# Masked x hats of a deformable convolution broadcast by way of memory instead of by matmul

**Profile.** How to read it: one execution, slowest core, us unless ns; L and a number is a source line. 1 busy time by engine, 2 the same in 40 slices (tenths; PEclk the granted TensorE clock), 3 DMA queues, 4 the chain that set the end, 5 groups by cost and what they waited for, 6 DMA issues and landing times.

```text
span 264.1 us, 4933 instructions
## 1 busy us (share of the span) xinstructions
PE 211.4 (80%) x1632; PEld 96.2 (36%) x1632; DVE 165.8 (63%) x298; ACT 131.6 (50%) x266; POOL 90.1 (34%) x97
## 2 busy tenths in 40 slices
PE   3599889699898989898999636295989899967740
PEld 1243345345454535454544202123524332322310
DVE  4545468679797978888898557042395861355250
ACT  2605577575776768585853373143203634235410
POOL 7500588279495959495870020000000000000000
PEclk9997799979999999999999985566865955976595
DMA  7052100101201010100000000000000000000010
GB/s 251 6 128 80 35 20 27 38 9 27 65 16 45 2 44 4 38 9 0 2 0 2 1 1 18 5 1 25 0 0 0 0 0 0 0 0 13 0 62 9
DMA packets 4530, 6.50 MB, mean 25 GB/s; under 512 B 974, under 2 KB 3696, under 8 KB 4501
## 3 DMA queue, kind: packets, MB, share of 16 engines
q1 hardware_dynamic: 3893, 5.32, 6.5%
q10 hardware_dynamic: 608, 0.82, 1.0%
HBM read 4.03 MB, written 0.82 MB: 18 GB/s over the span
## 4 chain that ended last, share of the span: by engine, by line
PE 66%; DVE 11%; issue 7%; ACT 7%; DVEq 3%; DMA 3%; SPq 0%; ACTq 0%
PE EX L669 14%; PE HY L656 11%; PE EX L645 5%; PE EX L818 4%; PE EX L608 3%; DVE WT L1205 3%; PE EX L635 3%; PE HY L831 3%; PE HY L889 2%; PE HY L883 2%; PE HY L575 2%; PE EX L621 2%; PE HY L839 2%; PE HY L797 2%; PE EX L883 1%
## 5 line engine op out<-in xcount | busy, mean ns | idle before, releaser
L1205 DVE TENSOR_TENSOR WT<-HY,HX 110x520 f32<-110x520 f32 (+2 forms) x144 | 82.4, 623 | 21.3 <-PE HY L656 16.3
L669 PE MATMUL EX<-WT,ZT 110*32 110x260 f32 (+3 forms) x576 | 45.8, 364 | 0.4 <-DVE WT L1205 0.4
L997 ACT ACTIVATE HX<-EX 110x400 f32<-110x400 f32 x72 | 35.8, 497 | 16.8 <-PE EX L645 14.6
L656 PE MATMUL HY<-YP,const_f 128*110 128x260 f16 (+3 forms) x288 | 41.2, 266 | 0.3 <-DVE WT L1205 0.3
L399 POOL TENSOR_TENSOR XQ<-CH,MK 64x400 f16<-64x400 f32 x23 | 23.7, 1032 | 41.4 <-ACT CH L970 40.4
L656 PEld LDWEIGHTS HY<-YP,const_f 128*110 128x110 f16 x288 | 31.3, 130 | 13.3 <-issue 10.8
L401 POOL TENSOR_TENSOR CH<-CH,MK 64x400 f32<-64x400 f32 x23 | 25.6, 1115 | 1.8
L645 PE MATMUL EX<-XQ,const_f 128*110 128x400 f16 x72 | 24.5, 341 | 0.5 <-ACT HX L997 0.3
L403 POOL TENSOR_TENSOR XQ<-CH,XQ 64x400 f16<-64x400 f32 x23 | 23.5, 1020 | 1.8
L1095 ACT ACTIVATE PT<-EX 100x800 f32<-100x800 f32 x16 | 12.5, 834 | 14.3 <-PE EX L821 14.3
L635 PE MATMUL EX<-WH,XI 128*110 128x288 f16 x32 | 10.9, 342 | 7.9 <-ACT CH L965 7.2
(11 more groups left out here) (185 smaller groups left out, 280.2 us busy)
## 6 DMA issues: line engine op xcount, KB each, us to landing
MK<-mask_scratch SPq DMA_DIRECT2D x7, 281.2 KB
XI<-XPHL SPq DMA_DIRECT2D x12, 60.5 KB, 2.2
const_f<-in_const_f SPq DMA_DIRECT2D x1, 640.5 KB, 5.4
X<-in_x SPq DMA_DIRECT2D x2, 200.0 KB, 3.7
mask_scratch<-MSK SPq DMA_DIRECT2D x2, 200.0 KB, 2.0
out<-H SPq DMA_DIRECT2D x2, 200.0 KB, 2.0
W<-in_w_conv ACTq DMA_DIRECT2D x1, 288.0 KB, 4.3
const_f<-in_const_f ACTq DMA_DIRECT2D x1, 274.0 KB, 3.5
```

The source lines that it names most:

```text
L656: last = nc.tensor.matmul(HY[0:PIX, 2 * pair + bank, at:at + rows * WW], sel_y[:, at_sel:at_sel + PIX], YP[m % 2][:, g, lo * WW:(lo + rows ...
L669: last = nc.tensor.matmul(acc[O * j:O * (j + 1), lo * WW:(lo + rows) * WW], ZT[m % 2][:, j, O * t:O * (t + 1)], WT[k % 3][:, bank, at:at + ...
L997: nc.scalar.activation(HX[t % XAHEAD][:, :], hxp[0:PIX, 0:HW], ACT.Copy).then_inc(s.hx_done, 1)
L1205: last = nc.vector.tensor_tensor(WT[k % 3][:, :, at:at + rows * WW], HY[0:PIX, 2 * pair:2 * pair + 2, at:at + rows * WW], windows(HX[t % X ...
```

**Starting point.**

| what | value |
|---|---|
| measured time | 266.73 us, median of 3 runs (264.69 to 270.56) |
| profiled execution | 265.95 us, its span 264.1 us |
| TensorE matmul busy | 211.4 us (80%) |
| VectorE busy | 165.8 us (63%) |
| ScalarE busy | 131.6 us (50%) |
| GpSimd busy | 90.1 us (34%) |
| HBM read, written | 4.03 MB, 0.82 MB |

**Task.**

```python
# x: [8, 32, 20, 20].  A 3x3 deformable convolution, then some attention/feed-forward steps on the tokens.
om = lax.conv_general_dilated(x, w_off, (1, 1), [(1, 1), (1, 1)], ...) + b_off[None, :, None, None]
o1, o2, m = jnp.split(om, 3, axis=1)
mask = jax.nn.sigmoid(m)
off = jnp.concatenate([o1, o2], axis=1).reshape(B, K * K, 2, H, W)
dy, dx = (off[:, :, 0], off[:, :, 1])
py, px = dy + base_y[None], dx + base_x[None]
sampled = bilinear_gather(x, py, px) * mask[:, None]        # [B, C, 9, H, W], zero outside the image
out = jnp.einsum('bckhw,ock->bohw', sampled, wk) + b_dcn[None, :, None, None]
# then batch norm over (b, h, w), y * sigmoid(y), added to x; layer norm over channels;
# 33 steps, each of which may do attention and/or a feed-forward, chosen by argmax of the first token
```

**Modification.** The high parts, low parts and the spread matmul of the masked x hats go. GpSimd multiplies the x hats by the mask in place, in fp32. For each group of three taps SyncE writes them to a tensor in memory (60 rows of 400), and for each tap it reads that tap's 20 rows back five times over into HX, one of five buffers. VectorE waits for that transfer. A pixel tile is 5 rows of 20 columns, 100 partitions, without padding; the convolution of the offsets leaves out the columns and rows that fall outside. The pixels' matmul has a PSUM bank of its own (pZ, where the x spread was) and waits for the copy before it, not for an Abs; CH is double. ScalarE does an image's preparation of tap 0 ahead of the sums of the image before. All low parts of the y hats are on GpSimd. Hats are scaled by 1024, and the division is now in the copy of ZT. SyncE issues all these transfers, the masks and arguments among them.

```diff
...
-PADW, PADR = WW + 2, HH + 2
-PADN = PADW * PADR
 NT = 4
 YT_ROWS = HH // NT
-PIX = YT_ROWS * PADW
+PIX = YT_ROWS * WW
 PARTS = 4
 GT = 3
 NG = TAPS // GT
...
 SPLITS = 3
 RELU_A, RELU_V = ((0, 1, 2), (0, 1)), ((3,), (2, 3))
-XAHEAD = 3
+HXN = 5
 SCALE = float(1.0 / np.sqrt(C))
 KEYS = 4
 OP_BITS = 5
...
+def units_through(tap):
+
+    near = B * TAPS
+    return tap + 1 if tap < near else near + FULL.per_tap * (tap + 1 - near)
+
+
+NEAR, FULL = Pass(True), Pass(False)
+
+
 def metaformer_program(nc, ins, out):
     ctx = ExitStack()
...
+        hat_dram = nc.dram_tensor("hat_scratch", [2, NG, GT * WW, HW], FP32).ap()
 
 
         const_f32 = sb("const_f32", [128, sum(F32_COLS.values())])
...
-        CH = sb("CH", [128, NG, HW])
+        CH = [sb(f"CH{p}", [128, NG, HW]) for p in range(2)]
         MK = [sb(f"MK{p}", [128, NG, HW]) for p in range(2)]
         YP = [sb(f"YP{p}", [128, NG, HW], FP16) for p in range(2)]
-        XQ = [sb(f"XQ{p}", [128, NG, HW], FP16) for p in range(2)]
         ZT = [sb(f"ZT{p}", [PIX, NT, TAPS * O]) for p in range(2)]
-        HX = [sb(f"HX{p}", [PIX, HW]) for p in range(XAHEAD)]
+        HX = [sb(f"HX{p}", [PIX, HW]) for p in range(HXN)]
         WT = [sb(f"WT{p}", [PIX, 2, 512]) for p in range(3)]
 
...
         EX = pb("EX", [128, 4, 512])
-        hxp, acc, pA, pB = (EX[:, i] for i in range(4))
+        pZ, acc, pA, pB = (EX[:, i] for i in range(4))
 
...
 
         def y_lows(eng, run, m, g):
 
-            n = run.image(m, NG, g + 1)
-            eng.wait_ge(s.hi_y, n)
-            done = s.lo_yv if g in LOW_TAPS else s.lo_yp
-            eng.tensor_tensor(YP[m % 2][64:128, g, :], CH[0:64, g, :], YP[m % 2][0:64, g, :], ALU.subtract).then_inc(done, 1)
-
-        def wait_y_lows(eng, run, m, g):
-
-            own = [i for i in range(NG) if (i in LOW_TAPS) == (g in LOW_TAPS)]
-            wait(eng, s.lo_yv if g in LOW_TAPS else s.lo_yp, run.image(m, len(own), own.index(g) + 1))
-
-        def x_parts(eng, run, m, g, first=False):
+            eng.wait_ge(s.hi_y, run.image(m, NG, g + 1))
+            eng.tensor_tensor(YP[m % 2][64:128, g, :], CH[m % 2][0:64, g, :], YP[m % 2][0:64, g, :], ALU.subtract).then_inc(s.lo_y, 1)
+
+        def masked(eng, run, m, g, first=False):
 
             if first:
                 eng.wait_ge(s.mask_sb, g + 1)
             elif g == 0:
                 eng.wait_ge(mask_in[m % 2], (run.image(m) + 1) // 2 * 16)
-            n = run.image(m, NG, g + 1)
-            eng.wait_ge(s.hat_y, n)
-            rows, lows = slice(64, 128), slice(0, 64)
-            eng.tensor_tensor(XQ[m % 2][rows, g, :], CH[rows, g, :], MK[m % 2][rows, g, :], ALU.mult).then_inc(s.hi_x, 1)
-            eng.wait_ge(s.hi_x, n)
-            eng.tensor_tensor(CH[rows, g, :], CH[rows, g, :], MK[m % 2][rows, g, :], ALU.mult).then_inc(s.hat_x, 1)
-            eng.wait_ge(s.hat_x, n)
-            eng.tensor_tensor(XQ[m % 2][lows, g, :], CH[rows, g, :], XQ[m % 2][rows, g, :], ALU.subtract).then_inc(s.lo_x, 1)
+            eng.wait_ge(s.hat_y, run.image(m, NG, g + 1))
+            rows = slice(64, 64 + GT * WW)
+            x = CH[m % 2][rows, g, :]
+            eng.tensor_tensor(x, x, MK[m % 2][rows, g, :], ALU.mult).then_inc(s.hat_x, 1)
 
         def load_far(eng, register):
 
...
                 sp.dma_start(MK[m % 2][64:64 + GT * WW, :, :].rearrange("p g n -> p (g n)"),
                              src.unsqueeze(1).to_broadcast([GT, WW, NG * HW])).then_inc(mask_in[m % 2], 16)
 
+            def x_hats(run, m, k):
+
+                g, i = divmod(k, GT)
+                n = run.tap(m, k)
+                if i == 0:
+                    sp.wait_ge(x_out[g], 16 * run.image(m, 1, 1))
+                wait(sp, s.w_done, units_through(n - HXN))
+                sp.dma_start(HX[n % HXN][:, :], hat_dram[m % 2, g, WW * i:WW * (i + 1)].unsqueeze(0).to_broadcast([YT_ROWS, WW, HW])).then_inc(hx_in[n % HXN], 16)
+
+            def x_hats_out(run, m, g):
+
+                sp.wait_ge(s.hat_x, run.image(m, NG, g + 1))
+                sp.dma_start(hat_dram[m % 2, g], CH[m % 2][64:64 + GT * WW, g, :]).then_inc(x_out[g], 16)
+
+            def spreads(run, first=0, after=lambda m, k: None):
+
+                for m in range(B):
+                    for k in range(first if m == 0 else 0, TAPS):
+                        x_hats(run, m, k)
+                        after(m, k)
+                        if m + 1 < B and k in (6, 8):
+                            x_hats_out(run, m + 1, (6, 8).index(k))
+                        if m and k == 1:
+                            x_hats_out(run, m, 2)
+
             for h in range(NHALF):
                 sp.wait_ge(s.ln_hi, h + 1)
                 sp.wait_ge(s.ln_lo, h + 1)
                 images_in(sp, h, range(BQ) if h else range(2))
             masks_out(0)
+            arguments(0, (2, 3))
+            near = Run(NEAR)
+            x_hats_out(near, 0, 0)
+            for k in range(GT):
+                x_hats(near, 0, k)
+            x_hats_out(near, 0, 1)
             sp.wait_ge(s.msk_out, 16)
-            near = Run(NEAR)
-            for m in range(1, B):
-                if m == 2:
-                    arguments(0, (2, 3))
-                if m == BQ:
-                    arguments(1, range(BQ))
+            masks(near, 1)
+            x_hats_out(near, 0, 2)
+
+            def beside(m, k):
+                if (m, k) == (2, 2):
                     masks_out(1)
+                if (m, k) == (2, 4):
                     sp.wait_ge(s.msk_out, 16 * NHALF)
-                masks(near, m)
+                if k == 4 and m + 2 < B:
+                    masks(near, m + 2)
+                if (m, k) in ((2, 5), (2, 7), (3, 0), (3, 2)):
+                    arguments(1, (((2, 5), (2, 7), (3, 0), (3, 2)).index((m, k)),))
+
+            spreads(near, GT, beside)
 
             def full(run):
-                for m in range(B):
-                    masks(run, m)
+                masks(run, 0)
+                masks(run, 1)
+                for g in range(NG):
+                    x_hats_out(run, 0, g)
+                spreads(run, 0, lambda m, k: masks(run, m + 2) if k == 8 and m + 2 < B else None)
 
             far, live, op = (sp.alloc_register(f"sp_{r}") for r in ("far", "live", "op"))
             load_far(sp, far)
...
                     if not (run.kind.near and m == 0 and g == 0):
-                        x_parts(pool, run, m, g, first=run.kind.near and m == 0)
-                    if g not in LOW_TAPS:
-                        y_lows(pool, run, m, g)
+                        masked(pool, run, m, g, first=run.kind.near and m == 0)
+                    y_lows(pool, run, m, g)
 
             near = Run(NEAR)
             for m in range(B):
...
                 ky, kx = divmod(t, KS)
+                (y, y_in, rows), (x, x_in_at, cols) = ((max(0, 1 - k), max(0, k - 1), n - abs(k - 1)) for k, n in ((ky, HH), (kx, WW)))
                 for i in range(BQ):
-                    last = nc.tensor.matmul(bank[C * i:C * (i + 1), 0:HW], w_off(t), XI[:, BQ * h + i, ky:ky + HH, kx:kx + WW],
+                    out_rows = bank[C * i:C * (i + 1), 0:HW].rearrange("p (y x) -> p y x", x=WW)
+                    last = nc.tensor.matmul(out_rows[:, y:y + rows, x:x + cols], w_off(t), XI[:, BQ * h + i, y_in:y_in + rows, x_in_at:x_in_at + cols],
                                             start=False, stop=(t == TAPS - 1))
                 if t == TAPS - 1:
                     last.then_inc(s.conv_done, 1)
...
-                wait(pe, s.zt_done, run.image(m, NT, g))
+                wait(pe, s.hat_abs, run.image(m, NG, g))
                 if m >= 2:
                     h = m // BQ
                     pe.wait_ge((s.om_in0, s.om_in1)[h], 16 * (8 if h else 4))
...
 
             def pixels(run, m, j):
 
-                if j < NG:
-                    pe.wait_ge(s.hat_abs, run.image(m, NG, j + 1))
-                else:
-                    pe.wait_ge(s.zt_done, run.image(m, NT, j))
-                nc.tensor.matmul(pA[0:PIX, 0:TAPS * O],
-                                 XI[:, m, 1 + j * YT_ROWS:1 + (j + 1) * YT_ROWS, :].rearrange("p y x -> p (y x)"), w_dcn,
+                wait(pe, s.zt_done, run.image(m, NT, j))
+                nc.tensor.matmul(pZ[0:PIX, 0:TAPS * O],
+                                 XI[:, m, j * YT_ROWS:(j + 1) * YT_ROWS, :].rearrange("p y x -> p (y x)"), w_dcn,
                                  start=True, stop=True).then_inc(s.z_done, 1)
-
-            def spread_x(run, m, t):
-
-                g, i = divmod(t, GT)
-                if i == 0:
-                    pe.wait_ge(s.lo_x, run.image(m, NG, g + 1))
-                wait(pe, s.hx_done, run.tap(m, t))
-                nc.tensor.matmul(hxp[0:PIX, 0:HW], sel_x[:, PIX * i:PIX * (i + 1)], XQ[m % 2][:, g, :], start=True, stop=True).then_inc(s.repx_done, 1)
 
             def spread_y(run, m, k):
 
                 g, i = divmod(k // run.kind.per_tap, GT)
```

(109 more changed lines are left out.)

5 lines of the change are left out of this document (removed).

**Outcome.** Change in run time: +6.2%.

The kernel takes 283.06 us after the change (279.55 to 285.47, 4 runs) and 265.71 us before it in the same comparison (264.53 to 270.56): a ratio of 1.0625, 95% interval 1.0479 to 1.0771. It is slower, where 250 us had been forecast. The profiled execution took 285.47 us, its span is 283.7 us; it is the longest of the four, in the slower of two states that a kernel's executions show, 2% above the shortest, so its windows lie a little high.

A forecast was written before the change was run, and what follows sets the result against it. TensorE was taken to set the pace, 11.6 us an image in place of 14.0: 266.7 - 17 (seven images) - 1.5 (image 0) + 2 (argument transfers) = 250 us, 80% between 244 and 259 us.

The forecast's parts named there:

- The step that failed: HX transfers in the tap loop: issue 0.6 us, landing 2.2 us later, thirteen an image 8 us of 11.6; in time.
- a lead of four taps: HX loads in the tap loop: each issued four taps, 4.6 us, ahead, so it should be in time.
- the 11.6 us that I gave the whole image: Tap loop, per image: TensorE's chain of 14.0 us less 1.5 and 0.9 us, with VectorE next at about 11.0.
- The way to a slower kernel that I named: Broadcast loads hold the queue 1.2 us each, 15.6 us an image, about 280 us; slower by over 2% had 0.06.
- the spread matmul's 1.5 us: Tap loop: each tap's spread matmul holds TensorE's chain 0.17 us, 9 times an image; 1.5 us off.
- 0.9 us of the gap between images: Image's end: the pixel matmul no longer waits for ScalarE's Abs, which goes ahead of the sums; 0.9 us off.
- the 1.5 of image 0: Image 0, which also carries the second convolution: 1.5 us saved.
- VectorE's two multiplies: Tap loop: 1.18 us a tap, 10.6 us an image, about 11.0 with semaphores; the next limit, under 11.6.
- The start: Start of image 0: gains about nothing, since two transfers in a row replace work on ScalarE.
- The 2 us for the transfers of the hats' arguments: Images 2 and 3: eight more transfers of the arguments fall among the loads; 2 us allowed as cost.

**Why the prediction was wrong.**

**The main cause.** The kernel got slower because each load of HX, 160 kB broadcast from memory, is served by five of the 16 DMA engines. Its access pattern has the five copies outermost, and the masks' load has three rows outermost. The tap loop moved a flat 119 GB/s with 35% of the DMA engines' time busy, packets of its queue were under way in 99% of the loop, exactly five in 54%, and 1600 bytes in 67 ns on each of five engines are 119 GB/s. With only the order of rows changed, so that x (20) is outermost in both loads, and the bytes and the number of loads kept, the kernel took 256.4 us in place of 283.1, and was faster than the kernel before (ratio 0.968, 0.959 to 0.977). The queue then had 409 packets more for the same bytes, which is one for each engine that the 72 HX loads (from five to ten) and the 7 mask loads (from three to ten) gained. Seven images of the loop took 99.0 us in place of 123.6; three profiled executions with the narrow loads had 118.0 to 124.8. Up to the last statistics of the batch normalization, behind the loop, that kernel was 21.2 us quicker than the changed one, but only 2.7 us quicker than the kernel before; the rest of its gain, 6.8 us, lies in unedited stages that had a higher granted clock (0.76 against 0.69). The Trainium skill, "DMA: Bandwidth & Descriptors", "Rules for kernel authors", warns that a leading zero-stride broadcast of c copies confines the whole transfer to at most c engines; the two rates here agree.

**The step that failed.** I priced a transfer by its issue (0.6 us) and by the 2.2 us to landing of a small load with 64 partitions, and compared those with a lead of four taps (I wrote 4.6 us; four ninths of 11.6 are 5.2, and either seemed enough). From that I had the loads in time, at no cost but 2 us. I never priced how long the engines work on it. Twenty packets of 67 ns in a row are 1.34 us on each of five engines. Nine loads are 12.1 us an image, already over the 11.6 us that I gave the whole image. The masks' load, 20 packets of 185 ns on each of three engines, adds 3.7 us, and the three writes of hats, four packets each on 15 engines by the count of packets, some 0.8 us. On the three engines that carry all of them this makes 16.6 us; measured were 17.7. That the three are among the five is what the packets under way show: five rows of 1600 bytes at once when there was none of a mask load (56% of that time), and two beside three of a mask load (63%). With the HX loads on ten engines and only the mask loads left on three, the kernel took 274.8 us, 18 us more than with both on ten. The mask load of the kernel before showed the same thing: 58 to 96 GB/s with one or two tenths of the engines busy. A lead of some taps hides a latency, but not a rate: with eight buffers in place of five the kernel took 285.4 us.

**The way to a slower kernel that I named** was in the broadcast loads, but at the wrong place in them. I put it at the queue of SyncE, held for 1.2 us by each issue. An issue took 0.7 us, and with the loads spread the chain did go through that queue, for 6.4 us ahead of the wait for the arguments of image 4; but in the changed kernel what was slow lay behind it, in the DMA engines. That my 280 us came near the result was luck. The chance of 0.06 was far too low for a term that no row had measured at this shape.

**What I got right.** The part of the sum on the compute engines held. I had 11.6 us an image from the spread matmul's 1.5 us and 0.9 us of the gap between images. With the HX loads after the first five left out, images 1 to 6 took 11.9 us in the mean (11.1 to 12.9), the gap was 0.1 us, and seven images took 87.4 us in place of 102.4, 15 us less; my terms for these seven, six times 2.4 and the 1.5 of image 0, had been 16. VectorE's two multiplies stayed at 1.14 to 1.18 us a tap and did not become the limit. The start was no worse, the loop beginning 4 us earlier. So the gain is there, and the loads take back 36 us of loop time (123.6 less 87.4; 31 us by the shortest profiled loop with such loads, 118.0).

**How the stalls were made larger.** After stalls TensorE's granted clock fell to 0.5 (1.2 GHz of 2.4), in the changed kernel's loop for four stretches of 10 to 20 us and one of 3. A tap's products then hold the chain for 1.01 us instead of 0.56, and TensorE's matmuls in the seven images took 111.1 us of busy time against 84.3 without the loads. The split of the 36 us into waiting for data and working at half the clock isn't shown: nothing was run that held one of them fixed, and both went together when the loads went. The two trade places from kernel to kernel: with the hats' arguments issued earlier VectorE waited 32 times for HX, 34.8 us in all, where the changed kernel's VectorE had 15 such waits and 23.9 us; its granted clock over the loop was 0.79 against 0.72, and the kernel still took 281.5 us.

**The 2 us for the transfers of the hats' arguments** were too small. TensorE waited 3.4 us for them, and in the kernel with the loads spread 5.4 us. But they were not the cause of the result: issued two to three taps earlier, they left it at 281.5 us (ratio 1.051, 1.035 to 1.066), and with the loads spread at 255.7 us, where the waits for HX grew from 8.6 to 13.1 us instead; that is not to be told from 256.4 us.

**What to carry to other kernels.**

Price a transfer three ways: the issue, the time to land, and the time that the engines it really uses are busy, summed over all transfers of one round of the loop. Look at the outermost dimension of both access patterns. Where a broadcast is outermost, as five copies or three rows, move the larger dimension there before anything else; here that alone turned 283 us into 256. And when a loop that TensorE paces starts to wait, count the half clock behind each stall with the stall.

**What the runs showed of the hardware that was not expected.**

- A load on few engines holds up other loads. With HX loads spread and only seven mask loads left as they were, three rows outermost, the kernel took 274.8 us; with those spread too, 256.4 us. One 288 kB load an image cost 2.6 us an image. VectorE waited 22.7 us for HX in the profiled loop (8.6 us with the mask loads spread), where GpSimd waited 5.7 us, once, for the masks themselves.
- The busy share of the DMA engines hides a full queue. The loop was limited by transfers at a share of 0.35, where five of 16 engines are 0.31; when the same bytes were spread, the share rose to 0.49 and the rate from 119 to 148 GB/s.
- One stall is paid for long after it. In the kernel with spread loads TensorE waited 5.4 us, until 81.7 us, and its clock was 0.50 over the whole of 80 to 96 us. It completed 81 matmuls in these 16 us, though the wait took only 1.7 of them; in the 16 us after that it completed 166, at 0.99.
